# Maximum products in quarters of TensorE's rows, each unit beside a score on the other half

**Profiler page.** The page is one execution under the profiler, slowest core; times in us unless marked ns, Lnnn a source line. Parts: engine busy times, 40 slices in busy tenths (PEclk is TensorE's granted clock), DMA queues, the critical chain, the costliest instruction groups (busy, mean ns, idle before and its releaser), DMA issues.

```text
span 731.9 us, 16107 instructions
## 1 busy us (share of the span) xinstructions
PE 669.0 (91%) x6464; PEld 196.3 (27%) x6464; DVE 658.5 (90%) x791; ACT 602.5 (82%) x1148; POOL 149.7 (20%) x122
## 2 busy tenths in 40 slices
PE   4598999999999989999999988999999999999992
PEld 1231222222222323332222233332222222222332
DVE  2969999999999986899999996799999999999567
ACT  4446989999999777779999977788999999999880
POOL 3437000000001143845000112939000110000000
PEclk9656999999999999999999999999999999999998
DMA  3525211111112211015112211014311311110021
GB/s 106 183 86 184 82 49 48 48 47 43 46 46 82 70 30 45 17 39 219 50 48 82 81 49 37 13 49 157 113 50 48 100 52 49 47 47 19 5 85 29
DMA packets 29083, 49.00 MB, mean 67 GB/s; under 512 B 5972, under 2 KB 10100, under 8 KB 29008
## 3 DMA queue, kind: packets, MB, share of 16 engines
q1 hardware_dynamic: 25088, 34.92, 15.2%
q0 software_dynamic: 3920, 13.04, 5.1%
HBM read 31.38 MB, written 16.11 MB: 65 GB/s over the span
## 4 chain that ended last, share of the span: by engine, by line
PE 62%; DVE 26%; ACT 4%; DMA 3%; issue 2%; SPq 1%; POOL 0%; DVEq 0%; ACTq 0%
PE PV L509 26%; DVE NM L814 19%; PE RG L491 18%; PE MX L431 11%; ACT PT L684 3%; DMA QD<-NB 2%; PE MX L576 1%; SPq L351 1%; DVE RDEN L1024 1%; DVE stats L907 1%; PE MX L618 1%; DVE NS L826 1%; PE RG L615 1%; PE MX L593 1%; PE MX L581 1%
## 5 line engine op out<-in xcount | busy, mean ns | idle before, releaser
L814 DVE TENSOR_REDUCE NM<-MX 128x1 f32<-128x1024 f32 x512 | 588.0, 1216 | 27.9 <-PE MX L431 26.5
L684 ACT ACTIVATE PT<-RG 128x512 f32<-128x512 f32 x1024 | 552.3, 600 | 73.2 <-PE RG L491 69.8
L509 PE MATMUL PV<-PT,VA 128*9 128x256 f32 x4096 | 312.6, 383 | 0.1
L491 PE MATMUL RG<-QD,KD 50*128 50x512 bf16 x1024 | 231.9, 390 | 7.7 <-ACT PT L684 6.0
L431 PE MATMUL MX<-KD,QD 48*128 48x512 bf16 x992 | 203.5, 387 | 20.0 <-DVE NM L814 13.8
L491 PEld LDWEIGHTS RG<-QD,KD 50*128 50x128 bf16 x1024 | 57.7, 93 | 234.8 <-ACT PT L684 197.2
L509 PEld LDWEIGHTS PV<-PT,VA 128*9 128x9 f32 x4096 | 64.6, 89 | 175.2 <-ACT PT L684 114.9
L431 PEld LDWEIGHTS MX<-KD,QD 48*128 48x128 bf16 x992 | 49.6, 94 | 54.3 <-DVE NM L814 37.6
L1154 POOL DMA_DIRECT2D ON<-head_sums x6 | 3.3, 550 | 267.9 <-DMA head_sums<-E 154.3
L1103 POOL TENSOR_TENSOR RN<-N,half_neg 128x64 f32<-128x64 f32 x4 | 42.2, 10561 | 28.9 <-ACT N L727 28.9
L709 ACT COPY E<-PV 128x512 f32<-128x512 f32 x32 | 18.6, 581 | 2.3 <-PE PV L509 2.3
(11 more groups left out here) (138 smaller groups left out, 271.1 us busy)
## 6 DMA issues: line engine op xcount, KB each, us to landing
QD<-q_parts SPq DMA_DIRECT2D x128, 96.0 KB
KD<-k_parts SPq DMA_DIRECT2D x128, 96.0 KB
q_parts<-QB POOLq DMA_DIRECT2D x9, 256.0 KB, 3.0
q_parts<-QB POOLq DMA_DIRECT2D x3, 768.0 KB, 6.5
k_parts<-KB POOLq DMA_DIRECT2D x9, 256.0 KB, 4.4
k_parts<-KB POOLq DMA_DIRECT2D x3, 768.0 KB, 6.5
head_sums<-E SPq DMA_DIRECT2D x124, 18.0 KB
QD<-NB SPq DMA_DIRECT2D x128, 2.0 KB
```

The costliest lines, as they stand in the source:

```text
L491: nc.tensor.matmul(bank(place), KD[rows, i, hh, s * 128:(s + 1) * 128], QD[rows, i, hh, half * HALF:(half + 1) * HALF], start=True, stop=T ...
L509: last = nc.tensor.matmul(PV[32 * g:32 * g + VROW, here], VA[:, p, v:v + VROW], PT[:, step % PT_STEPS, j, here], start=(s == 0 and part == 0),
L684: nc.scalar.activation(PT[:, step % PT_STEPS, j, :], bank(place), ACT.Exp).then_inc(exp_done, 1)
L814: nc.vector.tensor_reduce(NM[:, pm % 2, c:c + 1], double("unit", pm, qt, hh), AX.X, ALU.max, negate=True)\
```

**Starting point.**

| | before |
|---|---|
| median of 3 runs | 734.97 us |
| the profiled execution | 733.64 us |
| its span | 731.9 us |
| TensorE busy | 669.0 us (91%) |
| VectorE busy | 658.5 us (90%) |
| ScalarE busy | 602.5 us (82%) |
| reductions of the maxima, L814 | 512, 588.0 us busy, 1216 ns each |
| exponentials, L684 | 1024, 552.3 us busy, 600 ns each |
| score matmuls, L491 | 1024, 231.9 us busy |
| maximum matmuls, L431 (48 rows) | 992, 203.5 us busy |
| values matmuls, L509 | 4096, 312.6 us busy |

**Task.**

```python
q, k, v = (heads(layernorm(x) @ W.T + b) for W, b in ...)   # b h s 8
w = softmax(einsum('bhsd,bzhd->bhsz', q, k) / sqrt(8))
x = x + einsum('bhsz,bzhd->bshd', w, v) @ Wo.T + bo
...
attn = softmax(einsum('bhqd,bhkd->bhqk', (q / norm(q) + query_embedding) * softplus(temperature), k) / sqrt(8))
h = einsum('bhqk,bhkd->bhqd', attn, v)
x = x + (h * masked_gates.sum(-1, keepdims=True)) @ Wp.T + bp
```

**Modification.** The copies of the parts for scores stand once: QD and KD have the 48 rows of head 0 in rows 0 to 63 and those of head 1 in rows 64 to 127, and not each head in both halves. The units of all pairs but the first use only the three largest products (24 rows) from two new buffers, MQ and MK, which hold each head in two quarters (32 rows) of the half that this head's scores don't use; keys 0 to 511 use one quarter, keys 512 to 1023 the other. Loading a pair takes 4 transfers of 96 KB and 8 of 48 KB, where it took 8 of 96 KB; the first pair needs only the 4. In steps with two units and no extra, the first unit moves from behind scores 0 and 1 to between scores 2 and 3, and the second stays behind score 3. All other steps keep their order.

```diff
--- before.py
+++ after.py
@@ -178,8 +178,12 @@
 
 
 
-        QD = sb("QD", [128, BUFS, 2, S], BF16)
-        KD = sb("KD", [128, BUFS, 2, S], BF16)
+        QD = sb("QD", [128, BUFS, S], BF16)
+        KD = sb("KD", [128, BUFS, S], BF16)
+
+
+        MQ = sb("MQ", [128, BUFS, S], BF16)
+        MK = sb("MK", [128, BUFS, S], BF16)
 
         FQ = sb("FQ", [128, S], BF16)
         FK = sb("FK", [128, S], BF16)
@@ -246,6 +250,7 @@
         small_act = sem("small_act")
         small_ready = sem("small_ready")
         ld_parts = [sem(f"ld_parts{i}") for i in range(BUFS)]
+        ld_main = [sem(f"ld_main{i}") for i in range(BUFS)]
         ld_shift = [sem(f"ld_shift{i}") for i in range(BUFS)]
         ring_full, exp_done = sem("ring_full"), sem("exp_done")
         mx_ready, mx_taken = sem("mx_ready"), sem("mx_taken")
@@ -337,9 +342,16 @@
                 for to, scratch in ((QD, qc), (KD, kc)):
                     for hh in range(2):
                         head = slice(DH * (2 * p + hh), DH * (2 * p + hh + 1))
-                        for half in range(2):
-                            sp.dma_start(to[64 * half:64 * half + CROWS, i, hh, :], scratch[:, head, :])\
-                              .then_inc(ld_parts[i], 16)
+                        sp.dma_start(to[64 * hh:64 * hh + CROWS, i, :], scratch[:, head, :])\
+                          .then_inc(ld_parts[i], 16)
+                if p == 0:
+                    return
+                for to, scratch in ((MQ, qc), (MK, kc)):
+                    for hh in range(2):
+                        head = slice(DH * (2 * p + hh), DH * (2 * p + hh + 1))
+                        for kh in range(2):
+                            at = 64 * (1 - hh) + 32 * kh
+                            sp.dma_start(to[at:at + MROWS, i, :], scratch[0:3, head, :]).then_inc(ld_main[i], 16)
 
             def load_shift(p):
 
@@ -348,7 +360,7 @@
                 for hh in range(2):
                     for part in range(2):
                         r, n = 64 * hh + CROWS + part, 2 * TILES * part + TILES * hh
-                        sp.dma_start(QD[r:r + 1, i, hh, :], NB[n:n + TILES, p % 2, :]).then_inc(ld_shift[i], 16)
+                        sp.dma_start(QD[r:r + 1, i, :], NB[n:n + TILES, p % 2, :]).then_inc(ld_shift[i], 16)
 
             def store_result(p):
                 sp.wait_ge(evac, p + 1)
@@ -417,7 +429,7 @@
                     pe.wait_ge(ld_queries, 4 * 16)
                     pe.wait_ge(ld_first, 8 * 16)
                 elif pm and qt == 0 and hh == 0:
-                    pe.wait_ge(ld_parts[pm % BUFS], 128 * (pm // BUFS + 1))
+                    pe.wait_ge(ld_main[pm % BUFS], 128 * (pm // BUFS + (pm % BUFS > 0)))
                 wait_double("unit", pm, qt, hh)
                 tokens = slice(qt * 128, (qt + 1) * 128)
                 for kh in range(2):
@@ -426,8 +438,8 @@
                         rows = slice(64 * hh, 64 * hh + MROWS)
                         queries, keys = FQ[rows, tokens], FK[rows, here]
                     else:
-                        rows = slice(64 * kh, 64 * kh + CROWS)
-                        queries, keys = QD[rows, pm % BUFS, hh, tokens], KD[rows, pm % BUFS, hh, here]
+                        rows = slice(64 * (1 - hh) + 32 * kh, 64 * (1 - hh) + 32 * kh + MROWS)
+                        queries, keys = MQ[rows, pm % BUFS, tokens], MK[rows, pm % BUFS, here]
                     last = nc.tensor.matmul(double("unit", pm, qt, hh)[:, here], queries, keys, start=True, stop=True)
                 last.then_inc(mx_ready, 1)
 
@@ -481,15 +493,14 @@
 
                 i = p % BUFS
                 if s == 0 and j == 0:
-                    if p == 0:
-                        pe.wait_ge(ld_parts[0], 128)
+                    pe.wait_ge(ld_parts[i], 64 * (p // BUFS + 1))
                     pe.wait_ge(ld_shift[i], 64 * (p // BUFS + 1))
                 half, hh = j // 2, j % 2
                 place = score_at(p, s, j)
                 rows = slice(64 * hh, 64 * hh + CROWS + 2)
                 wait_bank(place)
-                nc.tensor.matmul(bank(place), KD[rows, i, hh, s * 128:(s + 1) * 128],
-                                 QD[rows, i, hh, half * HALF:(half + 1) * HALF],
+                nc.tensor.matmul(bank(place), KD[rows, i, s * 128:(s + 1) * 128],
+                                 QD[rows, i, half * HALF:(half + 1) * HALF],
                                  start=True, stop=True).then_inc(ring_full, 1)
 
             def values(p, s, part):
@@ -533,25 +544,42 @@
             def pair(p):
                 for s in range(TILES):
                     few = units(p, s)
+                    if (p, s) in EXTRA or len(few) != 2:
+                        pair_step(p, s, few)
+                        continue
                     scores(p, s, 0)
                     scores(p, s, 1)
-                    for unit in few[:1]:
-                        maximum(*unit)
                     values_of_step(p, s, 0)
                     if s == turn_step(p) and p + 1 < ALL_PAIRS:
                         turn(p + 1)
-                    if (p, s) in EXTRA:
-                        wait_double("extra", p, s)
-                        extra(p, s, 0)
-                        extra(p, s, 1)
+
                     scores(p, s, 2)
+                    maximum(*few[0])
                     scores(p, s, 3)
-                    if (p, s) in EXTRA:
-                        extra(p, s, 2)
-                        extra(p, s, 3)
-                    for unit in few[1:]:
-                        maximum(*unit)
+                    maximum(*few[1])
                     values_of_step(p, s, 1)
+
+            def pair_step(p, s, few):
+
+                scores(p, s, 0)
+                scores(p, s, 1)
+                for unit in few[:1]:
+                    maximum(*unit)
+                values_of_step(p, s, 0)
+                if s == turn_step(p) and p + 1 < ALL_PAIRS:
+                    turn(p + 1)
+                if (p, s) in EXTRA:
+                    wait_double("extra", p, s)
+                    extra(p, s, 0)
+                    extra(p, s, 1)
+                scores(p, s, 2)
+                scores(p, s, 3)
+                if (p, s) in EXTRA:
+                    extra(p, s, 2)
+                    extra(p, s, 3)
+                for unit in few[1:]:
+                    maximum(*unit)
+                values_of_step(p, s, 1)
 
             def extra(p, s, quarter):
 
@@ -1167,7 +1195,7 @@
                 nc.gpsimd.tensor_tensor(ONN[:, :], ON[:, :], RDEN[:, :], ALU.mult).then_inc(on_ready, 1)
 
             norm(0, 0)
-            nc.gpsimd.memset(KD[:, :, :, :].bitcast(F32), ONES).then_inc(ones_ready, 1)
+            nc.gpsimd.memset(KD[:, :, :].bitcast(F32), ONES).then_inc(ones_ready, 1)
             pool.wait_ge(q_first, 2)
             load_first(pool, "q", 0)
             pool.wait_ge(w_loaded, 48)
```

**Outcome.** The edit cost 15.6% of the run time.

The changed kernel took 850.6 us, the median of four runs (847.9 to 872.95), against 734.41 us: a ratio of 1.156 with a 95% interval of 1.152 to 1.161. (The ratio leaves out the run of 872.95 us, a slow one, with a granted clock of 0.88 against 0.91 in the others.) The profiled execution took 849.91 us. The forecast was 745 us, with 727 to 762.

A forecast was written before the change was run, and what follows sets the result against it. The prediction took VectorE's maxima to bound the kernel outside the turns of the schedule; 735 + 9 (bunching) + 6 (steps with twice the values) - 5 (recovery behind extras) = 745 us, range 727 to 762 us.

The forecast's parts named there:

- takes up to 2 x 0.22 us out of TensorE's step: Ordinary steps: score and maximum products share the array, shortening TensorE's 2.18 us step by up to 2 x 0.22 us.
- VectorE's 2.26 us for the two reductions of a step: Ordinary steps: eight reductions in 9.13 us, so 2.26 us a step of two, stay the limit after the change.
- The bunching: Second half of ordinary steps: next unit reaches VectorE at 2.25 us, wanted at 2.17; 0.08 us lost once in two steps.
- 9 + 6 us: 9 us: 0.04 us a step in some 220 ordinary steps; 6 us: steps with twice the values, 0.2 us in 30 pairs.
- the sum: From a unit's issue to the next unit's: values, scores, values, score, 1.77 us; plus 0.43 us to reach VectorE.
- Better recovery behind the extras: After steps with extra products: VectorE's lost time is recovered better, which may return 5 us.
- The premise that VectorE bounds the quiet stretches before: Kernel before, outside turns of the schedule: VectorE busy 118.82 of 120 us from 90 to 210 us, so maxima bound it.

**Why the prediction was wrong.**

It forecast 745 us and a loss of 10; the loss was 116 us.

- The step that failed: that letting scores and maximum products share the array "takes up to 2 x 0.22 us out of TensorE's step", so that VectorE's 2.26 us for the two reductions of a step stay the limit. (0.22 us is a slot here: the time that matmuls side by side need together.) I took the sharing from the diff. No row before showed a 50-row matmul beside a 24-row one, only equal sizes beside each other. The trace after shows that they never share. Score, unit, score and unit start 0.32 us apart, one slot of 0.22 us and 0.10 us for the change of size. TensorE's step became 2.70 us instead of 2.18, and TensorE the limit: VectorE idled 134.8 us before its reductions against 27.9.
- That is the main cause of the measured outcome: 24-row units, which take a quarter of the rows, alternate with 50-row scores, which take half, and each such change costs 0.10 us and all overlap of the two. A quiet pair of heads (no extra matmuls, full clock) went from 18.7 to 21.8 us, which makes about 63 of the 116 us. Shown from both sides: with the quarter-row units alone, in the old order of work, scores to unit went from 0.22 to 0.32 us and a quiet pair to 20.0 us; when the same 24 rows were padded with zeros to 40 and stood in halves, both were back (0.23 us, 18.7 us). With the new order kept and units of 48 rows beside the scores, score and unit started 0.01 us apart, and the kernel took 787.2 us. Padded units in the new order were not run.
- The Trainium skill, page TensorEngine Tiling (Array Packing), section Key Properties, says that changing the tiling mode, and not just the tile, drains the engine. The trace agrees, at 0.10 us a change, and adds that products on both sides of a change don't overlap. By that rule, with the 0.10 us that the trace before already had between units and values (0.32 us against 0.22), the sign and the size of TensorE's longer step could have been had before the run: one slot and three changes more a step, 0.22 + 0.30 = 0.52 us.
- The prediction left out the clock altogether. TensorE was at 1.2 GHz from about 105 to 165 us, which cost some 25 us: pairs took 30.1 and 37.0 us there, and 21.8 us at full clock.
- The rest of the 116 us, some 28, was lost before the first pair was done, in the pairs with extra matmuls and to shorter falls of the clock. I did not take it apart further.
- The bunching (both units of a step close together on two banks, so that the next one comes late for VectorE), priced at 9 + 6 us, hardly came to act in the changed kernel, as TensorE was slower than VectorE anyway: units waited 8.5 us for VectorE to free a bank, against 16.5 before. It is real. With the new order alone in the kernel before, the time was 766.1 us, 30 us more, although a TensorE step without a wait still took 2.18 us; but there each unit needs all rows and is ready 0.22 us later than in the sum, so this doesn't measure the 15 us themselves.
- "Better recovery behind the extras" (5 us back) didn't happen: the first four pairs with extra matmuls took 23.6, 33.6, 24.6 and 24.2 us, against 23.6, 28.7, 23.0 and 22.4. The one of 33.6 us had 10 us at half clock.
- The premise that VectorE bounds the quiet stretches before, at 2.26 us a step, is contradicted by no run, and the direction was right. But it was right for another reason than the one given.

**What to carry to other kernels.**

Before two products are put beside each other, look in the trace for two of those very sizes that start together; two that fit the rows but take different fractions of them (a half and a quarter) ran one after the other here, with 0.10 us lost at each change. Count the changes of size in a step as you count its slots, and pad the smaller product until it takes the same fraction of the rows as its neighbours (24 rows to 40 beside 50 here) where that costs no slot. And when three engines stand within a tenth of each other (VectorE 2.26 us a step, TensorE 2.18 and ScalarE less), work that only shortens the second can't gain, but an error in it soon becomes the limit.

**What the runs showed of the hardware that I had not expected.**

The granted clock stayed at half while TensorE was busy without a break: 60.00 of 60.00 us with the quarter-row units alone in the old order, after a wait of 3.58 us. With the same live rows in units that take halves, it was full again about 4 us after a wait of 4.29 us. In the changed kernel it fell after pauses of at most 0.81 us and stayed down for 60 us. The two kernels with 48-row units in ordinary steps had no such stretch in theirs. The one with the scores together and quarter-row units behind them had only falls of a few us (0.50 from 506 to 512 us, for one) and kept 0.946. So the long stretches came in the two kernels with the most changes of size; why the clock stayed down with them, these runs don't tell.

The Trainium skill, page TensorE: Matmul & The Clock Gate, section Part 1: The HAM clock gate (the "warmup" mystery), says that "the default state is throttled, and activity releases the throttle". The run with units padded to 40 rows agrees: back to full some 4 us after the wait. The two kernels with the most changes of size differ from it for 60 us: TensorE was busy for 60.00 us of 60 with the quarter-row units alone and for 58.99 us of 60 in the changed kernel, and the granted clock stayed at 0.50.
